# Keys and values of the last head stay in SBUF across three stages; the later two load queries alone

## The chip, the cores and the metric

The kernel runs on one core of a Trainium2 chip. The metric is the time of one execution in device microseconds (us). TensorE multiplies matrices, VectorE and ScalarE work on elements, GpSimd does the same more slowly, and SyncE does nothing but issue DMAs. SBUF is the on-chip memory of 128 partitions, PSUM the one that TensorE writes to. Engines run on their own and meet at semaphores.

## The reference

Two layers on `x` of shape (4, 192, 64, 64). Layer 0 is a state-space layer: group normalization, a projection, a causal convolution, a scan over the 4096 pixels with 16 states, a gate, a 3x3 convolution per channel and an output projection. Layer 1 is attention over the pixels with 4 heads of 48 channels:

```python
x = x + _L0_conv_ref(_gn(x), ...)      # scan, gate, conv 3x3, project
x = x + _L1_conv_ref(_gn(x), ...)      # attention
# inside layer 1
qkv = conv1x1(x, w_qkv) + b_qkv;  qkv = depthwise3x3(qkv, w_dw) + b_dw
q = _l2norm(q, axis=2);  k = _l2norm(k, axis=2)
attn = softmax(einsum('bhdn,bhdm->bhnm', q, k) * temperature)
out  = einsum('bhnm,bhdm->bhdn', attn, v)
out  = conv1x1(out, w_proj) + b_proj
```

## The kernel before

The four images go through a chain of stages, and between two stages stands a barrier of all engines. `layer0_project` (l0pre) makes the inputs of the scan of image b. `scan_and_attend` (mix) runs the scan of image b on VectorE and GpSimd and, beside it on TensorE and ScalarE, the attention of image b-1. `layer0_finish` (l0post) gates and convolves the result of the scan and projects it. `layer1_project` (l1pre) makes queries, keys and values of image b, and ends image b-1. Image 0 goes through these stages without attention; a loop takes images 1 to 3; a last mix and `layer1_finish` end image 3.

Attention is cut into 16 units per image: 4 heads times 4 chunks of 1024 queries. Each unit is 32 steps; a step multiplies 128 keys with the chunk's queries (L632), takes the exponential on ScalarE (L674) and multiplies it with 128 rows of values (L646). Of the 16 units of image b-1, in the order of heads, 13 run in mix, one, (3, 1), in l0post and the last two, (3, 2) and (3, 3), in l1pre.

The class `Attention` owns the buffers of one stage: the keys of one head, `k` (128 x 3 x 4096 in 16 bits, 3.1 MB), the values, `v` (128 x 32 x 48 numbers of 32 bits for a head, 0.8 MB, in rows of 64 of which 16 hold a column of ones and zeros), and `q`, `p`, `o`. Mix has two value buffers, and head h takes buffer `h % 2`; l0post and l1pre have one. `load` (L582 to L597) issues for a unit two query DMAs, for the first unit of a stage also eight DMAs of keys, and for a new head one of values. `ones_beside_v` (L616, L617) writes the column of ones on GpSimd.

Order in l0post: SyncE's program is a list. For channel block m = 0 to 2 and for each half of the image it issues y and z (L1010, L1011), from m = 1 on after the gate of the block before has read the buffer; behind the four transfers of m = 0 come the loads of attention. VectorE gates a half (L1070, L1071, two instructions), then runs nine filter taps (L1090, L1093) over quarters of the image; it begins with quarter 0 of block 0, gates the second half of block 0, gates both halves of block 1, and runs the next filter pass on two places. TensorE does the whole attention unit first and then the output products (L1044, L1047), and VectorE waits for these from the fifth pass on, since the products read the accumulators that it writes next. ScalarE takes the exponentials and copies the products out.

Order in l1pre: group normalization on VectorE (copies at L236, scaling at L1425), projections on TensorE (L1276) with attention steps between them, convolutions on VectorE (L1446), squares on ScalarE (L1370) for the lengths, and at the end the last step of image b-1 in pieces, which takes its buffers from attention that is over by then.

Of the kernel before, what the change touches and what calls it, by code (L numbers as in the profile page):

```python
# [6 lines left out]
F32 = mybir.dt.float32  # L7
F16 = mybir.dt.float16
# [7 lines left out]
L = H * W  # L16
CB = 96
NCB = C // CB
# [23 lines left out]
class Count:  # L42


    def __init__(self, sem):
        self.sem, self.n = sem, 0
# [484 lines left out]
class Attention:  # L531
# [2 lines left out]

    def __init__(self, ph, keep, dram, b, units, s_bufs, o_bufs, pairs=False):
        self.pairs = pairs
        self.keep, self.units, self.steps = keep, units, len(units) * KT
        self.s_bufs, self.o_bufs = s_bufs, o_bufs  # L540

        self.order = list(dict.fromkeys(h for h, _ in units))
        self.kv_bufs, self.q_bufs = min(2, len(self.order)), min(2, len(units))
        if not units:
            return
        pick = lambda name: dram[name][ds(b, 1)]
        self.dq = pick("q").rearrange("a h n r l -> (a h) r n l")
        self.dk = pick("k").rearrange("a h n r l -> (a h) r n l")
        self.dv = pick("v").rearrange("a h p t c -> (a h) p t c")
        self.do = pick("o").rearrange("a c l -> (a c) l")  # L550
        self.dden = pick("den").rearrange("a h l -> (a h) l")
        self.k = ph.sb("k", [128, NSB, L], F16)
        self.v = ph.sb("v", [128, self.kv_bufs, KT, VROW])
        self.q = ph.sb("q", [128, self.q_bufs, NSB, BANK], F16)
        self.p = ph.sb("p", [128, 3, TC])
        self.o = ph.sb("o", [VROW + HD + 1, o_bufs, BANK])
        self.s_ps = ph.ps("s", [128, s_bufs, TC])
        self.o_ps = ph.ps("o", [128, o_bufs, BANK])
        self.loaded = [ph.sem(f"attn_in{i}") for i in range(2)]
        self.k_in = [ph.sem(f"k_in{i}") for i in range(KT // QTR)]  # L560
        self.ones, self.s_ready, self.p_ready = ph.sem("v_ones"), ph.sem("s_ready"), ph.sem("p_ready")
        self.pv_done, self.o_ready = ph.sem("pv_done"), ph.sem("o_ready")
        self.stored = [ph.sem(f"o_stored{i}") for i in range(o_bufs)]

    def unit(self, i):
        h, chunk = self.units[i]
        return slice(h * HD, (h + 1) * HD), chunk * TC, self.order.index(h) % self.kv_bufs, i % self.q_bufs

    def new_head(self, i):
        return i == 0 or self.units[i][0] != self.units[i - 1][0]  # L570

    def need(self, i):

# [11 lines left out]
    def load(self, sp, i):  # L585
        rows, col, kv, qb = self.unit(i)
        h, sem = self.units[i][0], self.loaded[i % 2]
        if i >= 2:
            sp.wait_ge(self.pv_done, KT * (i - 1))
        for half in range(2):  # L590
            sp.dma_start(self.q[half * 64:(half + 1) * 64, qb, :, :], self.dq[h, :, :, ds(col + half * BANK, BANK)]
                         ).then_inc(sem, 16)
        if i == 0:
            for part in range(KT // QTR):
                self.load_keys(sp, i, part)
        if self.new_head(i):
            sp.dma_start(self.v[:, kv, :, 0:HD], self.dv[h]).then_inc(sem, 16)  # L597
# [14 lines left out]

    def ones_beside_v(self, pool):

        if self.units:
            pool.memset(self.v[:, :, :, HD + 1:], 0.0)  # L616
            pool.memset(self.v[:, :, :, HD:HD + 1], 1.0).then_inc(self.ones, 1)  # L617

# [17 lines left out]
    def weigh(self, pe, g):  # L636

        i, t = divmod(g, KT)
        kv = self.unit(i)[2]
        if g == 0:  # L640
            pe.wait_ge(self.ones, 1)
        pe.wait_ge(self.p_ready, g + 1)
        if t == 0 and i >= self.o_bufs:
            pe.wait_ge(self.o_ready, i - self.o_bufs + 1)
        for half in range(2):
            mm = pe.matmul(self.o_ps[half * VROW:(half + 1) * VROW, i % self.o_bufs, :], self.v[:, kv, t, :],  # L646
                           self.p[:, g % 3, half * BANK:(half + 1) * BANK], start=(t == 0), stop=(t == KT - 1))
        mm.then_inc(self.pv_done, 1)
# [49 lines left out]
        act.activation(*self.sums(i), ACT.Copy).then_inc(self.o_ready, 1)  # L698


def scan_and_attend(nc, keep, dram, b, scan, units):

# [1 line left out]


    with Phase(nc, "mix") as ph:
        att = Attention(ph, keep, dram, b, units, *((2, 1) if scan else (3, 2)), pairs=True)
        PIECES = TC // BANK  # L710
        PER = DB * PIECES
        STATES = NST * NTC
# [246 lines left out]
            nc.sync.sem_clear(sem)  # L959


def layer0_finish(nc, io, keep, dram, x, x_stats, b, units):


    with Phase(nc, "l0post") as ph:
# [2 lines left out]
        pad = ph.sb("pad", [128, DB, PADW, PADW])  # L968
        acc = ph.sb("acc", [128, 2, DB, TC])
        ps = ph.ps("ps", [128, 3, BANK])  # L970
        att = Attention(ph, keep, dram, b - 1, units, 2, 1)
        x_in, border = ph.sem("x_in"), ph.sem("border")
        yz_in = [ph.sem("yz_in0"), ph.sem("yz_in1")]
        gated, tap, conv = ph.sem("gated"), ph.sem("tap"), ph.sem("conv")
# [145 lines left out]
                    statistics(t)  # L1120


def layer1_project(nc, io, keep, dram, x, x_stats, b, units):

    with Phase(nc, "l1pre") as ph:
# [3 lines left out]
        w_qkv = ph.sb("w_qkv", [CB, NCB, 3 * C])  # L1131
        pad = ph.sb("pad", [CB, 2, PADW, PADW])
        qkv = ph.sb("qkv", [CB, 2, L])
        sq = ph.sb("sq", [CB, 2, TC])
        hi = ph.sb("hi", [CB, L], F16)
        lo = ph.sb("lo", [CB, L], F16)
        inv_b = ph.sb("inv_b", [CB, L])
# [3 lines left out]
        ps = ph.ps("ps", [128, 2, BANK])  # L1141
        ss_ps = ph.ps("ss", [128, BANK])
        gn = GroupNorm(ph, keep, x, ps[:, 0, :], False, x_stats)
        att = Attention(ph, keep, dram, b - 1, units, 2, 1)
        spare = att.k[:, :, :].rearrange("p n l -> p (n l)").bitcast(F32) if units else ph.sb("vt", [128, 2 * KT * HD])
        vt = spare[:, 0:2 * KT * HD].rearrange("p (h t c) -> p h t c", h=2, t=KT)
        w_loaded, x_norm, border = ph.sem("w_loaded"), ph.sem("x_norm"), ph.sem("border")
# [12 lines left out]
        if units:  # L1160
            fin_x = spare[0:CB, 2 * KT * HD:2 * KT * HD + NCB * BANK]

            fin_out = sq[:, :, :].rearrange("p i (k l) -> p i k l", k=NCB)
            den = ph.sb("den", [128, HEADS * L // 128])
            v_flat = att.v[0:CB, 0, :, :].rearrange("p t c -> p (t c)")
            views = [[att.p[0:CB, i, :] for i in range(3)],
                     [v_flat[:, 0:NCB * BANK], v_flat[:, NCB * BANK:2 * NCB * BANK], fin_x]]
            fin_o, fin_r, fin_x1 = ([views[i][k].rearrange("p (k l) -> p k l", k=NCB) for i in range(2)] for k in range(3))
# [418 lines left out]
def build(nc, io):  # L1587

    batches = io["x"].shape[0]
    scratch = {  # L1590
        "u": ([DB, 128, L], F32), "z": ([DB, 128, L], F32), "delta": ([DB, 128, L], F32), "y": ([DB, 128, L], F32),
        "bc": ([2 * NST, L], F32), "inv": ([8, L], F32), "rden": ([HEADS, L], F32),
        "x1": ([batches, NCB, CB, L], F32), "q": ([batches, HEADS, NSB, 4 * SB, L], F16), "k": ([batches, HEADS, NSB, 4 * SB, L], F16),
        "v": ([batches, HEADS, 128, KT, HD], F32), "o": ([batches, C, L], F32), "den": ([batches, HEADS, L], F32),
    }
    dram = {k: nc.dram_tensor(f"scratch_{k}", shape, dt, kind="Internal").ap() for k, (shape, dt) in scratch.items()}
    kept = {
        "ident": [128, 128], "group_mean": [CB, CB], "all_mean": [CB, CB], "head_sum": [CB, 2],
        "x_proj": [128, DB, DTR + 2 * NST], "dt_proj": [DTR, DB, 128], "w_proj": [CB, NCB, C],
        "chan": [CB, 3, NCB], "inner": [128, 7, DB], "le": [128, DB, 9], "a": [128, DB, NST],  # L1600
        "dw": [CB, 11, 6], "w_out": [128, DB, C], "temp": [128, 2, HEADS],
    }
    with ExitStack() as ctx:
        keep = {k: ctx.enter_context(nc.sbuf_tensor(f"keep_{k}", shape, F32)) for k, shape in kept.items()}
        keep["added"] = [ctx.enter_context(nc.semaphore(f"added{i}")) for i in range(TC // BANK)]
        setup(nc, io, keep)


        everything = [(h, chunk) for h in range(HEADS) for chunk in range(NTC)]

        def between(b, units0, units1):
            name = f"between{nc.next_id()}"
            with nc.sbuf_tensor(f"{name}_x", [CB, NCB, L], F32) as x, \
                    nc.sbuf_tensor(f"{name}_stats", [CB, NCB, NCH, 6], F32) as x_stats:
                layer0_finish(nc, io, keep, dram, x, x_stats, b, units0)
                layer1_project(nc, io, keep, dram, x, x_stats, b, units1)

        layer0_project(nc, io, keep, dram, 0)
        scan_and_attend(nc, keep, dram, None, True, [])
        between(0, [], [])  # L1620
        if batches > 1:
            with nc.Fori(1, batches) as b:
                layer0_project(nc, io, keep, dram, b)
                scan_and_attend(nc, keep, dram, b - 1, True, everything[:-3])
                between(b, everything[-3:-2], everything[-2:])
        scan_and_attend(nc, keep, dram, batches - 1, False, everything)
        layer1_finish(nc, io, keep, dram, batches - 1)

# [50 lines left out]
```

## Time and profile before

| what | value |
|---|---|
| median of 3 runs | 7546.62 us (7543.93 to 7546.97) |
| the profiled execution | 7549.32 us |
| its span, first to last instruction | 7547.4 us |
| TensorE, busy | 5206.2 us (69%) |
| VectorE, busy | 5228.6 us (69%) |
| ScalarE, busy | 4165.9 us (55%) |
| GpSimd, busy | 2808.3 us (37%) |
| mean granted TensorE clock | 0.817 |
| first DMA of l0post | at 1037.93, 2629.38, 4320.34 and 6025.97 us |
| scaling of the normalization in l1pre (L1425) | at 1224.99, 2830.34, 4519.78 and 6226.64 us |

One execution holds four rounds, so the shares are means over stages with different limits; what a change in l0post or l1pre is worth is read from the stretches where these run. The execution of l0post at 1037.93 is the one before the loop, without attention; the other three have an attention unit.

### The profile page before, as it was taken

To read this page: it belongs to the slowest core of one execution; us is meant where nothing else is said; L and a number is where in the kernel's file an instruction comes from. 1 tells how busy PE (TensorE), PEld (TensorE's weight loads), DVE (VectorE), ACT (ScalarE), POOL (GpSimd) and SP (SyncE) were. 2 spreads that over 40 slices of the span, in tenths; PEclk is the share of its full clock that TensorE was granted. 3 is DMA by queue.
4 is the path that set the end of the run, shared out by engine and by line. 5 is a ranking of instruction groups with operands and counts; after the bars stand their busy time and mean duration, and the time that the engine had idled before them with its cause. 6 is when DMAs were issued, how large, how long until landed. Compare 5 with 4: busy or idle time off the path is not lost. (4 is left out here: it accounts for less than half of the span.)

```text
span 7547.4 us, 75077 instructions
## 1 busy us (share of the span) xinstructions
PE 5206.2 (69%) x24604; PEld 1726.8 (23%) x24604; DVE 5228.6 (69%) x6448; ACT 4165.9 (55%) x4708; POOL 2808.3 (37%) x2160
## 2 busy tenths in 40 slices
PE   7000005565898769775888769775888769789997
PEld 3000002321222213321222113321222113323332
DVE  6798988965888778765888778666888778700001
ACT  4333311135898725246888725246888625267774
POOL 0688930004788700004888600005788600000000
PEclk8555557677999888777999888777999888799998
DMA  2688761326988833436988832427888833411112
GB/s 100 189 205 211 192 171 28 101 104 174 225 205 209 223 104 77 125 106 183 222 207 208 224 106 66 136 101 187 218 209 207 209 105 77 125 42 34 32 33 73
DMA packets 382131, 1085.71 MB, mean 144 GB/s; under 512 B 122349, under 2 KB 149433, under 8 KB 362393
## 3 DMA queue, kind: packets, MB, share of 16 engines
q1 hardware_dynamic: 294128, 717.67, 32.6%
q0 software_dynamic: 55296, 302.01, 19.9%
q10 hardware_dynamic: 32296, 61.05, 2.7%
q8 instruction: 199, 3.26, 0.2%
q14 instruction: 212, 1.73, 0.1%
HBM read 574.14 MB, written 204.47 MB: 103 GB/s over the span
## 5 line engine op out<-in xcount | busy, mean ns | idle before, releaser
L923 DVE TENSOR_TENSOR_SCAN mix_ps_h<-mix_ps_h,mix_carry,mix_dbu 128x512 f32<-128x512 f32 x1536 | 1970.8, 1283 | 573.0 <-POOL mix_dbu L872 236.6
L674 ACT ACTIVATE mix_p<-mix_ps_s,keep_temp 128x1024 f32<-128x1024 f32 x1760 | 2110.3, 1201 | 354.3 <-PE mix_ps_o L646 176.9
L872 POOL TENSOR_TENSOR mix_dbu<-mix_du,mix_bc 128x512 f32<-128x512 f32 x1536 | 2072.1, 1604 | 327.7 <-DMA mix_bc<-scratch_bc 171.2
L632 PE MATMUL mix_ps_s<-mix_q,mix_k 64*128 64x512 f16 x10560 | 1398.8, 387 | 512.7 <-DMA mix_v<-scratch_v 273.7
L646 PE MATMUL mix_ps_o<-mix_p,mix_v 128*64 128x512 f32 x7040 | 1742.8, 617 | 0.1
L838 ACT ACTIVATE mix_ps_h<-mix_delta,keep_a 128x512 f32<-128x512 f32 x1536 | 1064.0, 693 | 689.2 <-DVE mix_hc L942 681.0
L942 DVE TENSOR_TENSOR mix_hc<-mix_ps_h,mix_bc 128x512 f32<-128x512 f32 x1536 | 1034.9, 674 | 0.0
L1044 PE MATMUL l0post_ps_ps<-l0post_acc,keep_w_out 128*96 128x512 f32 x384 | 194.1, 645 | 1059.1 <-DVE l0post_acc L1093 1059.1
L1446 DVE SCALAR_TENSOR_TENSOR l1pre_qkv<-l1pre_pad,keep_dw,l1pre_qkv 96x2048 f32<-96x2048 f32 x384 | 880.6, 2339 | 3.7
L632 PEld LDWEIGHTS mix_ps_s<-mix_q,mix_k 64*128 64x128 f16 x10560 | 408.0, 95 | 1787.3 <-ACT mix_p L674 642.5
L616 POOL MEMSET mix_v<- 128x960 f32 x4 | 3.6, 898 | 2118.4 <-POOLq L59 2118.4
L646 PEld LDWEIGHTS mix_ps_o<-mix_p,mix_v 128*64 128x64 f32 x7040 | 434.8, 138 | 908.2 <-issue 886.6
L694 DVE COPY mix_o<-mix_ps_o 113x512 f32<-113x512 f32 x16 | 11.1, 692 | 870.2 <-PE mix_ps_o L646 870.2
L1093 DVE SCALAR_TENSOR_TENSOR l0post_acc<-l0post_pad,keep_le,l0post_acc 128x1024 f32<-128x1024 f32 (+1 forms) x448 | 476.8, 1124 | 2.3
L882 POOL TENSOR_TENSOR mix_hc<-mix_hc 128x1536 f32<-128x1536 f32 x128 | 464.9, 3632 | 0.0
L887 POOL DMA_DIRECT2D mix_y<-mix_hc x384 | 392.8, 1023 | 179.3 <-DMA mix_y<-mix_hc 95.2
L345 PE MATMUL l0pre_ps_ps<-l0pre_x,l0pre_in_proj 96*128 96x512 f32 x768 | 397.2, 682 | 65.4 <-ACT l0pre_z_silu L403 36.8
L1276 PE MATMUL l1pre_ps_ps<-between_x,l1pre_w_qkv 96*96 96x512 f32 x768 | 369.6, 633 | 25.1 <-DVE between_x L1425 25.1
L1044 PEld LDWEIGHTS l0post_ps_ps<-l0post_acc,keep_w_out 128*96 128x96 f32 x384 | 66.2, 176 | 1176.5 <-issue 1014.0
L1059 ACT ACTIVATE between_x<-l0post_ps_ps 96x512 f32<-96x512 f32 x64 | 37.9, 592 | 453.5 <-PE l0post_ps_ps L1047 453.5
L1261 POOL MEMSET l1pre_pad<- 96x132 f32 x8 | 1.7, 211 | 769.4 <-POOLq L59 769.4
L1349 ACT ACTIVATE l1pre_pad<-l1pre_ps_ps,keep_dw 96x512 f32<-96x512 f32 x192 | 131.5, 685 | 276.7 <-PE l1pre_ps_ps L1276 276.7
(163 smaller groups left out, 4538.3 us busy)
## 6 DMA issues: line engine op xcount, KB each, us to landing
mix_y<-mix_hc POOLq DMA_DIRECT2D x384, 768.0 KB, 10.1
mix_bc<-scratch_bc SPq DMA_DIRECT2D x512, 512.0 KB, 7.1
mix_k<-scratch_k SPq DMA_DIRECT2D x96, 384.0 KB, 12.5
scratch_u<-l0pre_u_conv SPq DMA_DIRECT2D x12, 2048.0 KB, 6.3
scratch_z<-l0pre_z_silu ACTq DMA_DIRECT2D x12, 2048.0 KB, 6.3
mix_delta<-scratch_delta SPq DMA_DIRECT2D x48, 512.0 KB, 12.4
mix_du<-scratch_u SPq DMA_DIRECT2D x48, 512.0 KB, 13.8
scratch_y<-mix_y SPq DMA_DIRECT2D x32, 768.0 KB, 19.9
```

The source lines that it names most:

```text
L345: mm = pe.matmul(ps[:, t % 4, :], w_in[:, k, m * 128:(m + 1) * 128], x[:, k, c * BANK:(c + 1) * BANK], start=(k == 0), stop=(k == NCB - 1))
L632: mm = pe.matmul(self.s_ps[:, g % self.s_bufs, cols], self.k[rows, n, t * 128:(t + 1) * 128], self.q[rows, qb, n, :], start=(n == 0), stop ...
L646: mm = pe.matmul(self.o_ps[half * VROW:(half + 1) * VROW, i % self.o_bufs, :], self.v[:, kv, t, :], self.p[:, g % 3, half * BANK:(half + 1 ...
L674: act.activation(self.p[:, g % 3, :], self.s_ps[:, g % self.s_bufs, :], ACT.Exp, bias=self.keep["temp"][:, 1, h:h + 1], scale=self.keep["t ...
L838: act.activation(h[:, q % HBANKS, :], delta[:, j % 2, m, cols], ACT.Exp, scale=keep["a"][:, m, n:n + 1]).then_inc(da_ready, 1)
L872: pool.tensor_tensor(dbu[:, q % DBUS, :], du[:, j % 2, m, cols], bc[:, a % BCS, 0, cols], ALU.mult).then_inc(dbu_ready, 1)
L882: pool.tensor_tensor(hc[:, u % HCS, :, :], hc[:, u % HCS, :, :], hc[:, (u - PIECES) % HCS, :, :], ALU.add).then_inc(paired, 1)
L887: pool.dma_start(y[:, a // NST % 2, half, :, :], hc[:, u % HCS, :, :], accum_op=ALU.add, max_dma_last_dim=6144).then_inc(added[half], 16)
L923: dve.tensor_tensor_scan(h[:, q % HBANKS, :], h[:, q % HBANKS, :], dbu[:, q % DBUS, :], carry[:, col:col + 1], ALU.mult, ALU.add).then_inc ...
L942: dve.tensor_tensor(hc[:, u % HCS, m, :], h[:, q % HBANKS, :], bc[:, a % BCS, 1, cols], ALU.mult).then_inc(hc_ready, 1)
L1093: ins = dve.scalar_tensor_tensor(dst, src, w, dst, ALU.mult, ALU.add)
L1446: ins = dve.scalar_tensor_tensor(dst, src, w, dst, ALU.mult, ALU.add)
```

## The change

`Attention` takes a pair of buffers `kv` from outside and a flag `held`. In the loop, `build` allocates one key buffer and two value buffers around mix, l0post and l1pre and hands them to all three. Mix still loads every head and writes the ones. With `held`, a stage loads no keys and no values, writes no ones and does not wait for them; it finds head 3 in the key buffer and in value buffer 1. Queries are loaded as before. In l1pre the squares, which had a buffer `sq` of their own, go to value buffer 0, and the last step, which used value buffer 0, uses value buffer 1. Before the loop and after it nothing changes but names.

```diff
@@ Attention
-    def __init__(self, ph, keep, dram, b, units, s_bufs, o_bufs, pairs=False):
-        self.pairs = pairs
+    def __init__(self, ph, keep, dram, b, units, s_bufs, o_bufs, pairs=False, kv=None, held=False):
+        self.pairs, self.held = pairs, held
...
-        self.kv_bufs, self.q_bufs = min(2, len(self.order)), min(2, len(units))
+        self.kv_bufs, self.q_bufs = 2 if kv else min(2, len(self.order)), min(2, len(units))
...
-        self.k = ph.sb("k", [128, NSB, L], F16)
-        self.v = ph.sb("v", [128, self.kv_bufs, KT, VROW])
+        self.k, self.v = kv or (ph.sb("k", [128, NSB, L], F16), ph.sb("v", [128, self.kv_bufs, KT, VROW]))
...
-        return slice(h * HD, (h + 1) * HD), chunk * TC, self.order.index(h) % self.kv_bufs, i % self.q_bufs
+        return slice(h * HD, (h + 1) * HD), chunk * TC, (h if self.held else self.order.index(h)) % self.kv_bufs, i % self.q_bufs
     def new_head(self, i):
-        return i == 0 or self.units[i][0] != self.units[i - 1][0]
+        return not self.held and (i == 0 or self.units[i][0] != self.units[i - 1][0])
...
-        if i == 0:
+        if i == 0 and not self.held:
             for part in range(KT // QTR):
                 self.load_keys(sp, i, part)
...
-        if self.units:
+        if self.units and not self.held:
             pool.memset(self.v[:, :, :, HD + 1:], 0.0)
...
-        if g == 0:
+        if g == 0 and not self.held:
             pe.wait_ge(self.ones, 1)
@@ layer0_finish
-        att = Attention(ph, keep, dram, b - 1, units, 2, 1)
+        att = Attention(ph, keep, dram, b - 1, units, 2, 1, kv=kv, held=True)
@@ layer1_project
-        sq = ph.sb("sq", [CB, 2, TC])
-        att = Attention(ph, keep, dram, b - 1, units, 2, 1)
+        att = Attention(ph, keep, dram, b - 1, units, 2, 1, kv=kv, held=True)
+        sq = att.v[0:CB, 0, :, :].rearrange("p t c -> p (t c)") if units else ph.sb("sq", [CB, 2 * TC])[:, :]
...
-            v_flat = att.v[0:CB, 0, :, :].rearrange("p t c -> p (t c)")
+            v_flat = att.v[0:CB, 1, :, :].rearrange("p t c -> p (t c)")
@@ build
-                scan_and_attend(nc, keep, dram, b - 1, True, everything[:-3])
-                between(b, everything[-3:-2], everything[-2:])
+                with nc.sbuf_tensor("loop_k", [128, NSB, L], F16) as k, nc.sbuf_tensor("loop_v", [128, 2, KT, VROW], F32) as v:
+                    scan_and_attend(nc, keep, dram, b - 1, True, everything[:-3], (k, v))
+                    between(b, everything[-3:-2], everything[-2:], (k, v))
```

SyncE's program in the loop's l0post, between the last transfers of block 0 and the first of block 1. A row is line, operation, tensors and shape; ISA is the instruction that sets an address register; `-` is before alone:

```order
 L591 ISA
 L591 DMA l0post_q<-scratch_q 64x3x512
-L582 ISA
-L582 DMA l0post_k<-scratch_k 64x3x1024 x4
-L582 ISA
-L582 DMA l0post_k<-scratch_k 64x3x1024 x2
-L582 ISA
-L582 DMA l0post_k<-scratch_k 64x3x1024 x2
-L597 ISA
-L597 DMA l0post_v<-scratch_v 128x32x48
 L1010 DMA l0post_y_in<-scratch_y 128x2048
 L1011 DMA l0post_z_in<-scratch_z 128x2048
```

The y and z transfers of block 1 stand directly behind the query loads.

GpSimd's program in the same stage, its whole end:

```order
 L1029 MEMSET l0post_pad 128x2x66
 L1030 MEMSET l0post_pad 128x64x2
-L616 MEMSET l0post_v 128x32x15
-L617 MEMSET l0post_v 128x32
 L1001 UNCONDITIONAL_BRANCH
```

The two memsets of the values go; those of the padded image stay. The orders of TensorE, VectorE and ScalarE are the same but for names and line numbers.

## Rows read from the trace of the kernel before

**Rows 1.** The page, costliest groups: TensorE's output products of l0post.
```profile
L1044 PE MATMUL l0post_ps_ps<-l0post_acc,keep_w_out 128*96 128x512 f32 x384 | 194.1, 645 | 1059.1 <-DVE l0post_acc L1093 1059.1
```
**Rows 2.** Timeline (start us, us, engine), third loop pass, opening of l0post.
```profile
6028.27 1.43 SPq L591 DMA_DIRECT2D l0post_q<-scratch_q  x2
6029.89 8.64 SPq L582 DMA_DIRECT2D l0post_k<-scratch_k  x8
...
6036.73 10.53 DVE L1093 SCALAR_TENSOR_TENSOR l0post_acc<-l0post_pad,keep_le,l0post_acc 128x1024 f32<-128x1024 f32 x8
...
6040.24 16.75 SPq L1010 DMA_DIRECT2D l0post_y_in<-scratch_y  x1
```
**Rows 3.** Timeline, directly after; in brackets the idle time before and its end.
```profile
6048.31 1.22 DVE L1071 TENSOR_TENSOR l0post_pad<-l0post_y_in,l0post_z_in 128x1024 f32<-128x1024 f32 x1
...
6059.38 4.23 PE L632 MATMUL l0post_ps_s<-l0post_q,l0post_k 64*128 64x512 f16 x18 [50.40 <-DMA l0post_v<-scratch_v]
...
6064.33 1.23 DVE L1070 TENSOR_TENSOR l0post_pad<-l0post_y_in,l0post_z_in 128x1024 f32<-128x1024 f32 x1 [14.80 <-DMA l0post_z_in<-scratch_z]
...
6071.58 1.41 DVE L1090 TENSOR_SCALAR l0post_acc<-l0post_pad,keep_le 128x1024 f32<-128x1024 f32 x2
```
**Rows 4.** Timeline of l0post before the loop, without attention.
```profile
1060.63 1.22 DVE L1071 TENSOR_TENSOR l0post_pad<-l0post_y_in,l0post_z_in 128x1024 f32<-128x1024 f32 x1
...
1069.32 1.23 DVE L1070 TENSOR_TENSOR l0post_pad<-l0post_y_in,l0post_z_in 128x1024 f32<-128x1024 f32 x1 [5.20 <-DMA l0post_z_in<-scratch_z]
...
1071.60 1.41 DVE L1090 TENSOR_SCALAR l0post_acc<-l0post_pad,keep_le 128x1024 f32<-128x1024 f32 x2
```
**Rows 5.** Timeline of VectorE, the same place in loop passes one and two.
```profile
2651.58 1.22 DVE L1071 TENSOR_TENSOR l0post_pad<-l0post_y_in,l0post_z_in 128x1024 f32<-128x1024 f32 x1
...
2675.09 1.41 DVE L1090 TENSOR_SCALAR l0post_acc<-l0post_pad,keep_le 128x1024 f32<-128x1024 f32 x2
...
4342.62 1.22 DVE L1071 TENSOR_TENSOR l0post_pad<-l0post_y_in,l0post_z_in 128x1024 f32<-128x1024 f32 x1
...
4367.04 1.41 DVE L1090 TENSOR_SCALAR l0post_acc<-l0post_pad,keep_le 128x1024 f32<-128x1024 f32 x2
```
**Rows 6.** Stretch: us, busy (instructions) by engine, granted clock, DMA share, GB/s.
```profile
6038.00:6056.00 18.00, 0.00 (x0) 0.00 (x0) 11.28 (x10) 0.00 (x0) 0.00 (x0) 0.50 1.13 218
```
**Rows 7.** DMA issues: KB each, median us to landing.
```profile
l0post_q<-scratch_q SPq DMA_DIRECT2D x6, 192.0 KB, 11.6
```
**Rows 8.** Timeline of TensorE: third pass, then the end of l0post before the loop.
```profile
6117.99 2.81 PE L1044 MATMUL l0post_ps_ps<-l0post_acc,keep_w_out 128*96 128x512 f32 x6
...
1206.34 5.13 PE L1044 MATMUL l0post_ps_ps<-l0post_acc,keep_w_out 128*96 128x512 f32 x6 [4.28 <-DVE l0post_acc L1093]
```
**Rows 9.** Stretch, TensorE alone: us, busy (instructions), granted clock, DMA share, GB/s.
```profile
1206.30:1211.30 5.00, 4.96 (x7) 0.53 0.00 0
```
**Rows 10.** Timeline of VectorE, fifth filter pass of the four executions of l0post.
```profile
1131.62 1.42 DVE L1090 TENSOR_SCALAR l0post_acc<-l0post_pad,keep_le 128x1024 f32<-128x1024 f32 x2 [3.25 <-PE l0post_ps_ps L1047]
...
2735.80 1.42 DVE L1090 TENSOR_SCALAR l0post_acc<-l0post_pad,keep_le 128x1024 f32<-128x1024 f32 x2 [3.94 <-PE l0post_ps_ps L1047]
...
4426.34 1.42 DVE L1090 TENSOR_SCALAR l0post_acc<-l0post_pad,keep_le 128x1024 f32<-128x1024 f32 x2 [2.52 <-PE l0post_ps_ps L1047]
...
6132.17 1.42 DVE L1090 TENSOR_SCALAR l0post_acc<-l0post_pad,keep_le 128x1024 f32<-128x1024 f32 x2 [3.81 <-PE l0post_ps_ps L1047]
```
**Rows 11.** Timeline of VectorE, first copy of l1pre: before the loop, third pass.
```profile
1222.65 0.17 DVE L236 COPY l1pre_chan_stats<-l1pre_mean_var 96x2 f32<-96x2 f32 x1
...
6224.01 0.49 DVE L236 COPY l1pre_chan_stats<-l1pre_mean_var 96x2 f32<-96x2 f32 x1
```
**Rows 12.** Timeline of TensorE, first scores of l1pre, first loop pass.
```profile
2854.49 0.82 PE L632 MATMUL l1pre_ps_s<-l1pre_q,l1pre_k 64*128 64x512 f16 x6
```
**Rows 13.** Stretches, the scans (L923) alone: us, busy (count), clock, DMA share, GB/s.
```profile
200.00:1020.00 820.00, 491.13 (x384) 0.50 0.78 198
...
3300.00:4300.00 1000.00, 491.46 (x383) 0.90 0.78 199
```

More of the change, by code:

```diff
@@ L698, in read_by_scalar, with scan_and_attend @@
         act.activation(*self.sums(i), ACT.Copy).then_inc(self.o_ready, 1)
-def scan_and_attend(nc, keep, dram, b, scan, units):
+def scan_and_attend(nc, keep, dram, b, scan, units, kv=None):
     with Phase(nc, "mix") as ph:
-        att = Attention(ph, keep, dram, b, units, *((2, 1) if scan else (3, 2)), pairs=True)
+        att = Attention(ph, keep, dram, b, units, *((2, 1) if scan else (3, 2)), pairs=True, kv=kv)
         PIECES = TC // BANK
@@ L959, in scan_and_attend, with layer0_finish @@
             nc.sync.sem_clear(sem)
-def layer0_finish(nc, io, keep, dram, x, x_stats, b, units):
+def layer0_finish(nc, io, keep, dram, x, x_stats, b, units, kv):
     with Phase(nc, "l0post") as ph:
@@ L1120, in _, with layer1_project @@
                     statistics(t)
-def layer1_project(nc, io, keep, dram, x, x_stats, b, units):
+def layer1_project(nc, io, keep, dram, x, x_stats, b, units, kv):
     with Phase(nc, "l1pre") as ph:
@@ L1143, in layer1_project @@
         gn = GroupNorm(ph, keep, x, ps[:, 0, :], False, x_stats)
-        att = Attention(ph, keep, dram, b - 1, units, 2, 1)
+        att = Attention(ph, keep, dram, b - 1, units, 2, 1, kv=kv, held=True)
+        sq = att.v[0:CB, 0, :, :].rearrange("p t c -> p (t c)") if units else ph.sb("sq", [CB, 2 * TC])[:, :]
+        sq = sq.rearrange("p (i l) -> p i l", i=2)
         spare = att.k[:, :, :].rearrange("p n l -> p (n l)").bitcast(F32) if units else ph.sb("vt", [128, 2 * KT * HD])
@@ L1161, in layer1_project @@
             fin_x = spare[0:CB, 2 * KT * HD:2 * KT * HD + NCB * BANK]
-            fin_out = sq[:, :, :].rearrange("p i (k l) -> p i k l", k=NCB)
+            fin_out = sq.rearrange("p i (k l) -> p i k l", k=NCB)
             den = ph.sb("den", [128, HEADS * L // 128])
-            v_flat = att.v[0:CB, 0, :, :].rearrange("p t c -> p (t c)")
+            v_flat = att.v[0:CB, 1, :, :].rearrange("p t c -> p (t c)")
             views = [[att.p[0:CB, i, :] for i in range(3)],
@@ L1609, in build, with between @@
         everything = [(h, chunk) for h in range(HEADS) for chunk in range(NTC)]
-        def between(b, units0, units1):
+        def between(b, units0, units1, kv=None):
             name = f"between{nc.next_id()}"
@@ L1614, in between @@
                     nc.sbuf_tensor(f"{name}_stats", [CB, NCB, NCH, 6], F32) as x_stats:
-                layer0_finish(nc, io, keep, dram, x, x_stats, b, units0)
-                layer1_project(nc, io, keep, dram, x, x_stats, b, units1)
+                layer0_finish(nc, io, keep, dram, x, x_stats, b, units0, kv)
+                layer1_project(nc, io, keep, dram, x, x_stats, b, units1, kv)
         layer0_project(nc, io, keep, dram, 0)
```

## The prediction

> **What bounds the kernel now.** I read the page first, for the stages the change touches: the convolution stage (l0post, four executions) and the projection stage (l1pre, four). In l0post TensorE idles 1059.1 us ahead of its output products and VectorE ends nearly all of it [rows 1], so VectorE's chain sets that stage. The question is then only where VectorE waits, and whether the removed loads cause it. For that I read the timeline of the opening of l0post in the third loop pass, SyncE and VectorE side by side.
>
> SyncE issues, behind the first four transfers of y and z, two loads of queries, eight of keys (8.64 us) and one of values. The next y load, which belongs to channel block 1, is begun at 6040.24 and its issue alone takes 16.75 us [rows 2]: the queue is full. VectorE ends its work on block 0 with the half gate at 6048.31, then sits idle 14.80 us for z of block 1 and opens the next filter pass at 6071.58 [rows 3]. The same stage runs once without attention, before the loop, and there no key or value stands ahead of the y loads. The corresponding instants are 1060.63 and 1071.60, with one wait of 5.20 us, for the second halves, which cannot be asked for before the gate has emptied the buffer [rows 4]. That execution is the measured picture of what l0post becomes on VectorE.
>
> **The change part by part.** (1) *Nine DMAs gone from SyncE's opening of l0post, three times.* From the start of the last half gate on block 0 to the start of the filter pass: before, 6071.58 - 6048.31 = 23.27 us, 2675.09 - 2651.58 = 23.51 and 4367.04 - 4342.62 = 24.42 [rows 3, 5]; without the loads 1071.60 - 1060.63 = 10.97 [rows 4]. The savings are 12.30, 12.54 and 13.45, together 38.3 us, all on the path. What is late next is the second-half transfer, and its 5.20 us stay inside the 10.97. The query loads stay. They are 0.4 MB of traffic that the first execution does not have, 1.8 us even at the 218 GB/s below. The y of block 1 can be asked for when the first gate is done, which is by 6036.73 [rows 2], and VectorE wants it after its last half gate at 6048.31 [rows 3]: that cover of 12 us holds the load and the queries, so I cost them at nothing. Without it they would cost up to 1.8 us a pass. Bounds of the term: at most 5.20 more a pass (no wait left), 15.6 in all; at least, the case in the rivals where the queue stays slow.
>
> The traffic that goes ran at 218 GB/s [rows 6], so 3.9 MB of keys and values occupy some 18 us of the queue. The Trainium skill ("DMA: Bandwidth & Descriptors", section "Anatomy of one DMA — SWDGE (gpsimd) path") fits a transfer issued from GpSimd as 2.0 us and its bytes at 436 GB/s; an estimate by that page is 3.9 / 0.436 = 9 us a pass, a gain of 27 and a time of 7519. The trace does not agree for this piece: 218 GB/s, half of it. The same page says under "Specifications" that pieces under 512 B fall short of line rate, which fits values moved in rows of 48 floats.
>
> (2) *Attention in l0post starts earlier.* TensorE starts now at 6059.38, when the values have landed [rows 3], and reaches its first output product at 6117.99 [rows 8]: 58.6 us of attention. In the new order it needs the queries only. Their two issues take 1.43 us from 6028.27, so the second goes out at about 6029.0 [rows 2], and it lands 11.6 us later [rows 7]: a start at 6040.6 and an end at 6099.2. VectorE will want the first product 12.3 us earlier, at 6105.7, so attention is out of the way by 6.5 us. VectorE's wait for output products, now 3.94, 2.52 and 3.81, is 3.25 in the execution without attention [rows 10]; I take 3 x 3.25 against 10.27, a gain of 0.5 us. Bounds: no wait left gains 10.3; a slow clock in the first product of each pass loses 6.4, as follows. Before, TensorE comes straight from attention and its first six products take 2.81 us [rows 8]. After an idle time of 4.28 us six of them took 5.13 us at a granted clock of 0.53, near the 1.2 GHz level [rows 8, 9]. So 2.3 us a pass on top of 3.25 would make 16.7 against 10.27. I stay at 3.25, as TensorE came from idleness in that row too.
>
> The Trainium skill ("TensorE: Matmul & The Clock Gate", section "Part 1: The HAM clock gate (the "warmup" mystery)") says that an idle TensorE falls to 1.2 GHz and rises only with work. This speaks against an earlier end of attention, which opens an idle gap of some 6 us where there was none; by it the upper loss of this term holds, an estimated time of 7514. The row of the 4.28 us gap agrees; whether it happens at this place no row shows.
>
> (3) *Two memsets of values gone from GpSimd in each stage.* In l0post nothing waits for them. In l1pre they run beside the first small copies of the normalization: that copy takes 0.49 us with them and 0.17 without [rows 11]. I take 0.3 us a pass, 0.9 in all.
>
> (4) *Nine DMAs gone from the opening of l1pre, three times.* TensorE goes from projections straight into the first scores at 2854.49, with no idle time in front [rows 12]; what SyncE does next waits for the inverse lengths, far later. Hidden before, hidden after: 0. If attention had waited there at all, the row would have an idle bracket.
>
> (5) *Squares use value buffer 0, the last step uses value buffer 1 in place of 0.* Same shapes, same engines, no wait added: 0. The head index 3 falls on buffer 1 in both numberings, so the three last chunks read what the mixed stage left. (6) *Keys and values are placed first in the mixed stage*, so its other arrays get new addresses: 0. The scans took 491.13 us for 384 before the loop, where no attention arrays lie ahead of them, and 491.46 for 383 in a loop pass [rows 13]: other addresses, 0.3% apart.
>
> Sum: 38.3 + 0.5 + 0.9 = 39.7 us. The profiled execution took 7549.32 us, its span 7547.4 and 1.9 around it; its own value becomes 7509.6. It lies 2.7 above the median of the runs, 7546.62, so the prediction is 7506.9, say 7507.
>
> **The rivals.**
> *Attention does not start soon enough.* To be out of VectorE's way it must start by 6105.7 - 58.6 = 6047.1, and I expect 6040.6. Every microsecond beyond comes back as a wait of VectorE for products, until at today's start of 6059.38 the whole 12.3 are returned. For it: a query landing of 11.6 us is a median over six, and the y and z of block 1 are now asked for at 6036 and share the engines with it. Against it: queries stand ahead of those in the queue, and today they share with much more. Half way, 6053, returns 6 us a pass: 39.7 - 18 = 22, a time of 7525. Chance 0.06.
> *The queue stays slow.* If the 16.75 us issue came from y and z themselves, the wait would remain in part. Against it, the first execution issues the same transfer without delay and waits 5.20 us. By the byte rate alone, 27 us gained as above, 7519. Chance 0.06. If nothing at all goes, 7545; chance 0.02.
> *More than the sum.* TensorE still at the high clock, or second halves landing sooner, gains up to 10 more: about 7500. Chance 0.06.
> *Slower: the new addresses in the mixed stage.* One mechanism, all scans and their multiplications running slower because of where their operands now lie. A loop pass of it spends about 490 us in scans [rows 13], three passes 1470; 2.7% on these, 13 us a pass, eats the gain, and 4% makes 7507 + 59 = 7566. Nothing in the profile speaks for it, and the 0.3% above against. Chance 0.02.
>
> **How the numbers follow.** The forecast holds 0.78 with its own range of 7501 to 7514, made by the bounds of the product wait and a few microseconds of run-to-run spread (the three runs span 3). The range for 8 in 10 adds a part of the delayed-attention and slow-queue cases: 7500 to 7520. A change of 0.2%, 15 us, is about what a measurement of this kernel can tell from none. Faster by more than that: the forecast and the rivals at 7500, 7519 and 7525, 0.95 after rounding. Within it 0.03, slower 0.02.
>
> **What would show it.** Right: behind the queries the y load of block 1 is issued in under 1 us; VectorE's idle time before the block-1 gates is one wait of about 5 us; the stretch from last half gate to filter pass is near 11 us in all four executions; TensorE's first scores of l0post begin about 12 us after the query loads are issued, not 31; l1pre from its filter start on is unchanged; the mixed stage's scans stay at 1.28 us each. Wrong: a wait of VectorE for output products over 6 us (attention late), an idle time for z over 8 us (queue slow), or scans and GpSimd products of the loop over 1% longer.

## The result, and the profile after

The changed kernel took 7497.09 us (median of 5, 7486.4 to 7504.32), the kernel before 7543.93 (median of 5, 7529.74 to 7546.97): ratio 0.9938, 95% interval 0.9926 to 0.9949. The direction was right and the gain, 47 us, was larger than the 39.7 forecast; the time lies 3 us below the range of 7500 to 7520. Two later measurements of the same code gave 7502.39 (ratio 0.9947, 0.9934 to 0.9960) and 7503.63 (0.9951, 0.9937 to 0.9965), each beside the kernel before measured with it at 7540.94 and 7539.49: 38.6 and 35.9 us of gain by the medians. Both times lie inside the range. One profiled execution of the changed kernel took 7488.53 us, with a span of 7486.6, and the difference of the two spans, 61 us, is no measure of the change, as the table below shows.

The opening of l0post in the third loop pass, timeline of all engines, answers [rows 2, 3]:

```profile
5981.68 1.85 SPq L591 DMA_DIRECT2D l0post_q<-scratch_q  x2
5988.30 1.23 DVE L1070 TENSOR_TENSOR l0post_pad<-l0post_y_in,l0post_z_in 128x1024 f32<-128x1024 f32 x1 [25.96 <-DMA l0post_z_in<-scratch_z]
...
5990.69 0.33 SPq L1010 DMA_DIRECT2D l0post_y_in<-scratch_y  x1
...
5996.72 4.23 PE L632 MATMUL l0post_ps_s<-l0post_q,loop_k 64*128 64x512 f16 x18 [34.47 <-DMA l0post_q<-scratch_q]
...
6003.07 1.22 DVE L1071 TENSOR_TENSOR l0post_pad<-l0post_y_in,l0post_z_in 128x1024 f32<-128x1024 f32 x1
...
6011.72 1.23 DVE L1070 TENSOR_TENSOR l0post_pad<-l0post_y_in,l0post_z_in 128x1024 f32<-128x1024 f32 x1 [5.17 <-DMA l0post_z_in<-scratch_z]
...
6014.00 1.41 DVE L1090 TENSOR_SCALAR l0post_acc<-l0post_pad,keep_le 128x1024 f32<-128x1024 f32 x2
```

The y load of block 1 is issued in 0.33 us where it took 16.75, the wait for z is the 5.17 us of the execution without attention, and the gap from last half gate to filter pass is 6014.00 - 6003.07 = 10.93 us (11.16 and 10.96 in the other two passes; forecast 10.97). Attention starts 15.0 us after the query issue, not 31.1 (forecast about 12). Now the end of attention on TensorE and the wait of VectorE behind it, to be held against [rows 8, 10]:

```profile
6058.49 4.48 PE L1044 MATMUL l0post_ps_ps<-l0post_acc,keep_w_out 128*96 128x512 f32 x6 [3.64 <-DVE l0post_acc L1093]
```
```profile
6074.34 1.42 DVE L1090 TENSOR_SCALAR l0post_acc<-l0post_pad,keep_le 128x1024 f32<-128x1024 f32 x2 [3.57 <-PE l0post_ps_ps L1047]
```

TensorE was done and idle for 3.64 us; its first six products then took 4.48 us instead of 2.81. The first copy of l1pre takes 0.17 us again, against [rows 11]:

```profile
6164.28 0.17 DVE L236 COPY l1pre_chan_stats<-l1pre_mean_var 96x2 f32<-96x2 f32 x1
```

Times of the stages, from the first DMA of one to the first DMA of the next, in us, read from the timelines of SyncE. "Sum" is over four executions: the one before the loop and the three in it. The last mix, behind the loop, is left out (788.8 to 789.1 in all five), and so is l1pre, which is taken up below.

| profile | l0pre, sum | mix, loop passes | mix, sum | l0post, loop passes | l0post, sum |
|---|---|---|---|---|---|
| before | 827.8 | 888.4, 888.0, 902.4 | 3494.7 | 197.6, 196.1, 197.4 | 775.1 |
| before, again | 824.4 | 898.5, 892.0, 898.6 | 3505.5 | 195.9, 197.5, 195.8 | 771.8 |
| changed | 822.6 | 888.9, 886.7, 890.5 | 3480.1 | 184.3, 185.6, 184.3 | 737.4 |
| changed, again | 820.0 | 892.9, 895.3, 893.2 | 3496.4 | 184.0, 184.4, 183.8 | 734.7 |
| changed, third | 829.8 | 889.1, 887.9, 891.8 | 3486.6 | 183.9, 183.8, 183.4 | 733.9 |

Of the 61 us between the first and the third row, l0post in the loop holds 37.0. Mix has 14.6 and l0pre 5.2, where no instruction changed, and the four executions of l1pre 4.7 (1583.0 against 1578.3); between profiles of one and the same kernel mix moves by 11 and 16 us, and l0pre by up to 10.

### The profile page after: what moved, and what is told of

It is laid out like the page before. It is cut to its first block and busy times, and to the rows that moved or that the text cites. A ratio compares the mean times of both kernels' runs of the same rounds, so it can differ in the third digit from the quotient of the medians.

```text
span 7486.6 us, 74906 instructions
## 1 busy us (share of the span) xinstructions
PE 5196.9 (69%) x24604; PEld 1723.2 (23%) x24604; DVE 5227.3 (70%) x6448; ACT 4164.9 (56%) x4708; POOL 2805.0 (37%) x2148
## 5 line engine op out<-in xcount | busy, mean ns | idle before, releaser
L923 DVE TENSOR_TENSOR_SCAN mix_ps_h<-mix_ps_h,mix_carry,mix_dbu 128x512 f32<-128x512 f32 x1536 | 1971.0, 1283 | 558.3 <-POOL mix_dbu L872 231.0
L632 PE MATMUL mix_ps_s<-mix_q,loop_k 64*128 64x512 f16 x7488 | 1020.3, 389 | 468.7 <-ACT mix_p L674 228.9
L646 PE MATMUL mix_ps_o<-mix_p,loop_v 128*64 128x512 f32 x4992 | 1243.8, 620 | 0.1
L632 PEld LDWEIGHTS mix_ps_s<-mix_q,loop_k 64*128 64x128 f16 x7488 | 278.3, 95 | 1411.3 <-ACT mix_p L674 630.6
L646 PE MATMUL mix_ps_o<-mix_p,mix_v 128*64 128x512 f32 x2048 | 495.7, 605 | 0.0
L646 PEld LDWEIGHTS mix_ps_o<-mix_p,loop_v 128*64 128x64 f32 x4992 | 310.2, 139 | 652.7 <-issue 630.3
L632 PE MATMUL mix_ps_s<-mix_q,mix_k 64*128 64x512 f16 x3072 | 377.5, 379 | 33.7 <-DMA mix_v<-scratch_v 33.7
## 6 DMA issues: line engine op xcount, KB each, us to landing
mix_delta<-scratch_delta SPq DMA_DIRECT2D x48, 512.0 KB, 12.6
mix_du<-scratch_u SPq DMA_DIRECT2D x48, 512.0 KB, 13.5
```

The lines of the kernel that those rows point to most:

```text
L632: mm = pe.matmul(self.s_ps[:, g % self.s_bufs, cols], self.k[rows, n, t * 128:(t + 1) * 128], self.q[rows, qb, n, :], start=(n == 0), stop ...
L923: dve.tensor_tensor_scan(h[:, q % HBANKS, :], h[:, q % HBANKS, :], dbu[:, q % DBUS, :], carry[:, col:col + 1], ALU.mult, ALU.add).then_inc ...
```

## The experiments

**The kernel before, again.** No edit.

> The kernel before, unchanged, timed against itself. Theory A (the change gives 38 to 40 us, all in l0post, and the rest of the first measurement is scatter of the other stages): ratio 1.000, but single runs apart by 10 us or more, and in the trace mix and l0pre of the same loop pass differ from the first profile by up to 12 us while l0post stays at 196 to 198 us a pass. Theory B (some 7 us more come from another stage by a fixed mechanism): runs within 4 us of each other.

7539.61 us (median of 11, 7530.73 to 7555.94) against 7540.94 (median of 23, 7525.61 to 7554.87), ratio 1.0000 (0.9991 to 1.0009). The slowest and the fastest execution lie 25 us apart among the 11 and 29 among the 23, while l0post stays at 196 to 198 us (table above). Theory A holds; the spread that the first three runs showed, 3 us, was far too small.

**The changed kernel, again and a third time.** No edit.

> The changed kernel once more on a chip together with the kernel before. Theory A: 38 to 42 us faster (ratio about 0.9947), l0post 184 to 186 us a pass against 196 to 198. Theory B: again 45 us or more (ratio 0.994 or less), with another stage shorter in every pass.

> The changed kernel a third time, next to the kernel with the gates moved. Theory A: 37 to 42 us faster than before, ratio 0.9947 within 0.0013, l0post 183 to 186 us in each loop pass. Rival (the first measurement of 0.9938 was the true size): 0.994 or less.

Ratios 0.9947 and 0.9951, l0post 183.4 to 184.4 us. Theory A; the first ratio, 0.9938, is best read as a draw from the low side: its interval still holds 0.9947, and the kernel is the same.

**Addresses alone.** The buffers stay where the change puts them, and l0post and l1pre both load keys and values into them again and write the ones. The line in l0post; l1pre has the same:

```diff
-        att = Attention(ph, keep, dram, b - 1, units, 2, 1, kv=kv, held=True)
+        att = Attention(ph, keep, dram, b - 1, units, 2, 1, kv=kv, held=True, again="kv1")
```

> The changed buffers, but l0post and l1pre load keys and values of the head again into them and write the ones: only the places in SBUF differ from the kernel before. Theory A: same time as before, ratio 1.000 within 0.001, l0post again 196 to 198 us. Theory B (new addresses help the mixed stage): 5 to 10 us faster than before, ratio 0.999, mix shorter in all three passes.

7541.28 us (median of 12), ratio 1.0005 (0.9994 to 1.0016); l0post 195.6, 196.0 and 196.7; mix 890.4, 888.1 and 891.2. The gap in l0post is back at 24.03, 24.16 and 23.46 us. The rival of new addresses, in either sign, falls to within this interval (0.06% faster to 0.16% slower).

**The change in l0post alone.** The same edit in l1pre only.

> The change in l0post alone; l1pre loads keys and values again and writes the ones. Theory A: within 2 us of the changed kernel, 37 to 40 us faster than before; l1pre longer by 0.3 us at its first copies and nowhere else. Theory B (l1pre gains too): 5 us or more slower than the changed kernel.

7507.58 us (median of 5), ratio 0.9953 (0.9940 to 0.9966). That is 5 us above the changed kernel of the same measurement, which the spread of the runs can't tell from 0 or from theory B; the profile can. l1pre of the first two passes takes 398.1 and 398.7 us against 396.8 and 397.3, and its first copy is back at 0.49 us:

```profile
6199.39 0.49 DVE L236 COPY l1pre_chan_stats<-l1pre_mean_var 96x2 f32<-96x2 f32 x1
```

Over these two passes of every profile here, l1pre takes 397.7 us on average with the loads (four profiles) and 396.8 without (twelve; 396.5 in the three of the changed kernel). So it gained about 1 us a pass, of which 0.3 are seen at a place.

**Keys alone, values alone, loaded again in l0post.** `again="k"` and `again="v"`, one execution each, 7526.57 and 7501.60 us beside 7529.85 for the kernel before; these are read by their profiles, since single times scatter by as much.

> The changed kernel, but l0post loads the keys again (3.1 MB, 1536 pieces of 2 KB), not the values. Read in the trace: from the start of the last half gate on block 0 to the next filter pass (11.0 us in the changed kernel, 23.3 to 24.4 before). Theory pieces (the 4096 pieces of 192 bytes of the values are the slow part): keys run at 400 GB/s and take 8 us, gap 11 to 13 us. Theory bytes (218 GB/s for both, keys 80% of the delay): 14 us of transfer, gap 17 to 20 us.

> The changed kernel, but l0post loads the values again (0.8 MB in 4096 pieces of 192 bytes), not the keys. Same gap. Theory pieces: some 10 us of transfer, gap 13 to 16 us, and the next y issue blocked by several us. Theory bytes: 4 us of transfer, gap 11 us, no blocked issue.

Keys: l0post 192.8, 193.8 and 192.8 us, the wait for z of block 1 10.92 to 11.94 and then 2.6 us. Four stretches of the third pass (columns as in [rows 6]; TensorE, VectorE and ScalarE left out of this view, GpSimd alone), the first before the keys, three with them:

```profile
6011.14:6015.14 4.00, 0.00 (x0) 0.50 1.01 422
...
6019.14:6023.14 4.00, 0.00 (x0) 0.50 1.03 236
6023.14:6027.14 4.00, 0.00 (x0) 0.50 1.07 224
6027.14:6031.14 4.00, 0.00 (x0) 0.50 1.08 225
```

The keys, in pieces of 2 KB, move at little more than half the rate of the y and z in front of them (pieces of 8 KB), at a full share of the engines. A key load also writes 64 partitions where one of y writes 128, so no run here says whether the size of the pieces or the number of partitions is the reason. Values: l0post 183.1 to 183.6 us, no longer than without them, though the y issue was held up for 7.66 us:

```profile
5994.18 0.58 SPq L597 DMA_DIRECT2D loop_v<-scratch_v  x1
6001.12 7.66 SPq L1011 DMA_DIRECT2D l0post_y_in<-scratch_y  x1
```

Theory pieces falls: keys cost 9 us a pass, values nothing. Theory bytes fits: with keys alone it wanted a gap of 17 to 20 us, and the gaps are 19.61, 20.39 and 19.37; with values alone it wanted 11, and they are 10.99, 11.13 and 11.10. Its one miss is the y issue, which was held up with values alone too. The two do not add (9 and 0, but 12.4 to 13.5 together). The likely reason, argued and not tested, is the cover that VectorE's work on block 0 gives: the values, alone, fit into it, and behind the keys they do not.

**Keys and values on another queue.** ScalarE issues them, ahead of its attention work; SyncE no longer does:

```diff
             def _(act):
+                if units:
+                    att.load_kv(act, 0)
```

> The changed kernel, but l0post loads keys and values again, from ScalarE's queue, where nothing else waits. Theory order (y and z are late because they stand behind keys and values in SyncE's queue): gap 11 us, l0post 184 to 186 us. Theory engines (both queues share the transfer engines): the first gate comes later than 7.5 to 9 us after the stage's first DMA, the gap stays above 14 us, l0post above 190 us.

7663.65 us in one run beside 7529.85 for the kernel before: 134 us slower, of which l0post in the loop (234.7, 234.0 and 233.3 us) holds 111. Theory engines has its marks: the first gate comes at 10.3 to 10.8 us, and the gap is 18.3 to 18.6. But the waits at block 1, 6.2 to 6.9 and 5.8 to 6.3 us, are together about 5 us shorter than before. The loss is elsewhere, and neither theory had it. DMA issues of the third pass, and two rows of its timeline:

```profile
loop_k<-scratch_k ACTq DMA_DIRECT2D x8, 384.0 KB, 23.2
loop_v<-scratch_v ACTq DMA_DIRECT2D x1, 768.0 KB, 61.0
```
```profile
6172.87 4.07 PE L639 MATMUL l0post_ps_s<-l0post_q,loop_k 64*128 64x512 f16 x18 [89.52 <-DMA loop_v<-scratch_v]
```
```profile
6244.92 1.42 DVE L1099 TENSOR_SCALAR l0post_acc<-l0post_pad,keep_le 128x1024 f32<-128x1024 f32 x2 [42.75 <-PE l0post_ps_ps L1054]
```

The values landed 61 us after their issue (20.6 before; 65.4 and 58.8 in the other passes), attention started 71 us into the stage, and VectorE paid 43 us for it at the output products.

**Keys and values behind block 1.** Issued from SyncE after the transfers of m = 1.

> The changed kernel, but l0post loads keys and values again, behind the y and z of block 1. Theory A (late attention is paid one for one through the output products): gap 11 us, attention starts at 45 to 50 us after the stage's first DMA instead of 17, and VectorE's wait for products grows from 3.5 to 25 or 32 us; l0post 205 to 213 us. Rival (products can lag behind VectorE without cost): wait below 10 us, l0post about 186 us.

Third pass:

```profile
6100.07 4.23 PE L639 MATMUL l0post_ps_s<-l0post_q,loop_k 64*128 64x512 f16 x18 [67.20 <-DMA loop_v<-scratch_v]
```
```profile
6173.06 1.42 DVE L1099 TENSOR_SCALAR l0post_acc<-l0post_pad,keep_le 128x1024 f32<-128x1024 f32 x2 [28.39 <-PE l0post_ps_ps L1056]
```

l0post takes 214.8, 214.5 and 212.1 us (expected 205 to 213), and the kernel 7590.19 in one run. Theory A: attention 33 to 34 us later costs 24 to 25 us of waiting beyond the 3.57. The rest is its lead of 4 us, first products at the high clock (2.81 us for six), and a VectorE that came to them 3 to 5 us later itself. This is the rival "attention does not start soon enough", shown with its price; the changed kernel has some 4 us of lead and does not meet it.

**The second half gate first.**

```diff
                         gate(i, 0)
+                        gate(i, 1)
                         if i == 0:
                             convolve(places)
-                        gate(i, 1)
```

> The changed kernel with the second half gate of block 0 ahead of the first filter pass, so that the second halves of y and z of block 1 are asked for 11 us earlier. Theory A (the 5.2 us wait that is left comes from asking late): the wait before the gates of block 1 falls to 0 or 1 us, a wait of 1 us appears before the second gate, l0post 3 to 4.5 us shorter in all four executions, 12 to 18 us in all, about 7486 us. Rival (attention's end now sets the first product, which it leads by 3.6 us): the wait for products grows by what is won beyond that, l0post in the loop only 3 us shorter or less.

7497.66 us (median of 5, ratio 0.9946, 0.9932 to 0.9959). The wait before the gates of block 1 is gone, but a wait of 2.6 us before the loop and 3.8 to 4.0 in it stands before the second gate. l0post is 180.7, 182.8, 180.4 and 183.1: 2 us less on average, half of what was expected. The rival is not needed: TensorE was idle for 2.5 to 3.1 us before its first product. The second pass, 180.4, is the shortest of the three in the loop by more than 2 us: there TensorE had been idle for 2.51 us, ran its first six products in 2.79 us at a granted clock of 1.00, and VectorE waited 1.87 us; in the first, after 3.06 us, these were 4.48 and 3.57 us.

**Twelve more waits for SyncE, then four for TensorE.** In all profiles so far the first gate of l0post in the loop came 7.4 to 7.6 us after the stage's first DMA in every kernel that loads keys there with SyncE, and 8.2 to 9.1 in every one that does not load them at all, 1.2 us that the forecast did not have. The DMA view of the first 10 us of the stage shows one instruction load on queue q8 in the latter and none in the former; in the changed kernel, third pass (packets, MB, share of the engines):

```profile
q8 instruction: 1, 0.02, 0.6%
```

The first try, in SyncE's program behind the query loads:

```diff
+                        for _ in range(12 if units else 0):
+                            sp.wait_ge(gated, 2)
```

> The changed kernel with twelve waits more in SyncE's program of l0post, behind the query loads, each for the gate that the next instruction waits for anyway. They only make the program longer. Seen so far: the first gate of l0post comes 7.4 to 7.6 us after the stage's first DMA where no instruction load of queue q8 lies in the first 10 us, and 8.2 to 9.1 where one does, which is in every kernel without key loads there. Theory F (the instruction load shares a transfer engine with y and z, and its place depends on the program's length): the padding moves it, the first gate comes at 7.5 us, l0post 1.1 us shorter a pass, 3 us in all. Rival (it belongs to the missing key traffic): 8.2 to 9.1 us as in the changed kernel.

> The same twelve waits and the second half gate of block 0 ahead of the first filter pass. Theory F: first gate at 7.5 us, wait before the second gate 2.6 us as in the execution before the loop, l0post 181 us or less a pass, about 11 us less than the changed kernel in all; ratio to before 0.993 to 0.994. Rival (attention then ends after the first product is wanted): l0post in the loop no shorter than with the gates moved alone, 182 us.

Not moved: first gates at 8.6 to 8.9 us, q8 load there, l0post 184.4, 185.9 and 184.3 alone and 182.8 to 183.4 with the gates moved. Theory F falls for SyncE's program. The times were 7503.97 (ratio 0.9948) and 7486.90 (0.9929, 0.9915 to 0.9942); the latter is 11 us below the kernel with the gates moved alone, whose l0post is 3 us shorter in sum, so such a difference between medians of five says nothing here.

The second try, in TensorE's attention program, where the waits for keys stood:

```diff
+        if t % QTR == 0 and self.held and i == 0:
+            pe.wait_ge(self.loaded[i % 2], self.need(i))
```

> The changed kernel with four waits in TensorE's attention program of l0post and l1pre, at the places where the key waits stood, each for the queries that are there already. Theory F2 (the instruction load beside the first y and z belongs to TensorE's program, whose length the change altered): no q8 instruction load in the first 10 us of l0post in the loop, first gate at 7.4 to 7.6 us instead of 8.2 to 9.1, l0post 1 us shorter a pass. Rival (something else of the key loads): first gate as in the changed kernel.

> The same four waits and the second half gate of block 0 ahead of the first filter pass. Theory F2: first gate at 7.5 us, wait before the second gate 2.6 us, l0post 181 us a pass against 184, 6 to 11 us less than the changed kernel in all. Theory scatter (kernels with equal stage times differ by 5 to 10 us in their medians of five): its median lies anywhere from 7484 to 7499 us although its l0post is fixed within 1 us.

Moved: no q8 load in the first 10 us, first gates at 7.52, 7.44 and 7.46 us, l0post 183.0, 182.9 and 183.0, 1.2 us less than the changed kernel. Theory F2 holds as far as it can be read here: four waits in TensorE's program take the load out of these 10 us, and the first gate comes forward with it. In all profiles, 24 executions of l0post in the loop have that load and a first gate at 8.2 to 9.1 us; 21 have not and have it at 7.4 to 7.7 (the three with keys on ScalarE's queue aside). Why a load of 0.02 MB costs 1.2 us is open. The first gate of the third pass, whose stage began at 5993.54:

```profile
6001.00 1.23 DVE L1072 TENSOR_TENSOR l0post_pad<-l0post_y_in,l0post_z_in 128x1024 f32<-128x1024 f32 x1 [24.34 <-DMA l0post_z_in<-scratch_z]
```

Its time is 7502.51 (0.9945); 3 us in 7500 can't be seen in it. With the gates moved as well, l0post takes 180.0, 180.4, 180.2 and 180.9 us, 12 to 13 us less than the changed kernel in sum (721.5 against 734.7 and 733.9; 737.4 in its first profile), and the time is 7484.65 us (median of 6, 7475.51 to 7506.17), ratio 0.9927 (0.9912 to 0.9942). It is the lowest median of these kernels, but 7486.90 above can't be told from it, although their l0post differs by 9 us. Theory scatter is not refuted: the runs of this kernel spread over 31 us.

## Why the prediction was wrong, point by point

The mechanism and its size were right; the step that failed is the term for run-to-run spread in the range. Of the 9.8 us between 7506.92 and 7497.09, the kernel before itself moved by 2.7 (from the median of three runs, 7546.62, to that of five, 7543.93), and the gain was 7.1 larger than the sum, none of it, by the profiles, in l0post (37.0 against 38.8).

*The range*, in "How the numbers follow", allowed "a few microseconds of run-to-run spread (the three runs span 3)". 23 runs of the kernel before span 29 us, and the median of five changed runs moved by 6.5 us from one measurement to the next with nearly the same l0post. Besides, the time was set off from 7546.62, and the median of 23 runs is 7540.94: less the forecast 39.7 that is 7501.2, beside 7502.39 and 7503.63 measured. What moves between runs is mix and l0pre (table), whose spread the prediction never looked at; two executions of mix in the one profile, 888.0 and 902.4, already showed it. What moves mix stays open. So it is a matter of luck that the first measurement fell outside the range and two later ones of the same code inside.

*The main term* (38.3 us from the gap) was right: 12.4, 13.5 and 12.3 us a pass, against 12.5, 13.5 and 12.3 forecast. The mechanism is shown from both sides, since loads put back at new addresses bring it back whole.

*The first landing* was assumed unchanged and came 1.2 us later a pass (7.51 to 8.74 on average), a cost of 3.7 us that no term had. What goes with it is shown as far as TensorE's program goes: four waits more there and it is gone.

*The product wait* (0.5 us forecast) gave nothing: 10.3 us before, 10.5 after. Attention began at 16.6 to 17.4 us of the stage and not at 14.6, and was still 3.6 to 4.3 us early; the forecast of 6.5 was too large. After 3.64 us of idleness the granted clock over the first products was 0.60, nearer to the 1.2 GHz level than to the other; third pass of the changed kernel:

```profile
6058.50:6062.80 4.30, 4.30 (x6) 0.60 0.00 0
```

The Trainium skill ("TensorE: Matmul & The Clock Gate", section "Part 1: The HAM clock gate (the "warmup" mystery)") says that an idle TensorE falls back to 1.2 GHz, and the trace agrees. In the third pass with values alone loaded again, where attention ended 0.82 us before the first product, the clock was 1.00 and the wait of VectorE 1.87 us and not 3.57:

```profile
6069.10:6071.60 2.50, 2.50 (x6) 1.00 0.27 73
```
```profile
6083.25 1.42 DVE L1091 TENSOR_SCALAR l0post_acc<-l0post_pad,keep_le 128x1024 f32<-128x1024 f32 x2 [1.87 <-PE l0post_ps_ps L1048]
```

An end of attention just in time is worth 1.7 us a pass more than an early one; between these two lay the value I took, 3.25.

*The memsets* (0.9 us) were right to the row. *l1pre and the buffers* (0) were right within about 1 us a pass.

*The sum over l0post* was 37.0 us in the first pair of profiles and 37.7 over all five of the table (12.6 a pass), against 38.8 forecast. That it comes so close is partly luck. In the first pair the gap gave 38.2, the first landing took 3.7 and the product wait 0.2, and 2.8 came from a place that the prediction did not look at, the end of the stage. From the fifth filter pass to the first DMA of l1pre it took 91.22, 90.13 and 91.17 us, and then 89.25, 91.21 and 89.27. In the third pass, before:

```profile
6206.88 5.12 PE L1044 MATMUL l0post_ps_ps<-l0post_acc,keep_w_out 128*96 128x512 f32 x6 [4.28 <-DVE l0post_acc L1093]
...
6213.52 0.69 DVE L1104 BATCH_NORM_STATS2 between_stats<-between_x 96x6 f32<-96x512 f32 x1 [5.50 <-ACT between_x L1059]
```

and after:

```profile
6149.49 2.81 PE L1044 MATMUL l0post_ps_ps<-l0post_acc,keep_w_out 128*96 128x512 f32 x6 [2.88 <-DVE l0post_acc L1093]
...
6153.83 0.69 DVE L1104 BATCH_NORM_STATS2 between_stats<-between_x 96x6 f32<-96x512 f32 x1 [3.20 <-ACT between_x L1059]
```

The last products came after 4.28 us of idleness at a granted clock of 0.54, and after 2.88 us at 1.00; VectorE waits for their copy. The wait is 4.9 to 5.5 us in all six loop passes of the kernel before, 3.2 in eight of nine of the changed one, and 4.9 to 5.4 in all three with keys and values loaded again at the new places. What sets it no run shows.

*The rivals.* Byte rate alone, 9 us a pass, is refuted by the 12.3 to 13.5 measured. "More than the sum" named 7500, close to the first time, but by a product wait that would vanish; it stayed at 10.5. The prediction laid the slow 218 GB/s on the small pieces of the values, and the keys, in pieces of 2 KB, ran at 224 to 236 GB/s where y and z reached 422. The Trainium skill ("DMA: Bandwidth & Descriptors", section "Specifications") gives 512 bytes as the least size for full rate; the keys are above that and were slow all the same, so this bound does not explain them.

## What to carry to other kernels

A load that nobody waits for can still be the one that sets the time, by standing in the queue ahead of one that is waited for; look at the issue time of the transfer behind it and at the same stage run without it. Before a gain of half a per cent is bounded, compare the executions of each unchanged stage within the profile: their scatter belongs in the range. And before bulk loads are moved to another engine's queue to get them out of the way, ask who waits for them: here it cost 43 us a pass at the products.

## What the hardware showed that was not expected

Keys in pieces of 2 KB moved at 224 to 236 GB/s with all transfer engines at a full share, little more than half the 422 of the y and z loads. Values in pieces of 192 bytes, behind the keys on ScalarE's queue and beside SyncE's large pieces, took 59 to 65 us to land, against 20.6 behind the keys in SyncE's queue. Where one instruction load lay in the first 10 us of the stage, the first gate came 1.2 us later, and four waits in TensorE's program decided whether it lay there. Six output products took 2.79 to 2.81 us at a granted clock of 1.00, and 4.48 at 0.60. In kernels that differ in nothing that runs in mix, an execution of mix in the loop took from 883 to 904 us; why is open.
